# Two convolutions and the end of propagation, re-staged from pairs of super-blocks to single super-blocks

## The edit

`node_pass` is replaced by `node_steps`, for the same three stages. All loops are written out, and waits are on constants. One super-block is taken at a time, with the gathers, flips and spreads of the next one issued inside its step. Three sums that VectorE made become second terms of a matmul: state plus gathered sums (before W), the skip in gcn2 (`center2`), and the state times 1.1 in appnp_end (`grown`). gcn1's two multiplications work in place on a bank and ScalarE copies the result out (`keep_v`). gcn2's spread takes the maximum instead of masking and adding. A flip takes the two halves in one 128x128 transpose, four per super-block in place of eight. Loads, gathers included, have four buffers in gcn1 and appnp_end, two in gcn2. Stores of rows and totals are issued by ScalarE. In the core below the helpers that only wrap an instruction are left out, as is the part for the kind "attend", which nothing calls.

```diff
+def node_steps(kind, direction, tab_in, tab_out, tot_in, tot_out, x_in, x_out, skip=None, layer=0, B_res=None):
+    gcn1, gcn2, last_, attend = (kind == k for k in ("gcn1", "gcn2", "appnp_end", "attend"))
+    normed, signed = not gcn1, gcn1 or last_
+    idx_all = idx_src_gl if direction == "R" else idx_src_gf
+    hs = halves(direction)
...
+    DEPTH = 2 if gcn2 else 4
...
+    stores = ["xkept"] + (["totkept"] if tot_out is not None else []) + (["kept"] if tab_out is not None else [])
+    with stage(counts, dmas, stores) as (block, S, sbt, pst):
+        deep = lambda n, dt=f32: sbt(n, [P, DEPTH, SUP], dt)
+        two = lambda n, dt=f32: sbt(n, [P, 2, SUP], dt)
+        G = sbt("G", [P, DEPTH, QJ, 2, D])
+        K, TOT, X = deep("K", bf16), deep("TOT"), deep("X")
+        AG, XO, ST = two("AG"), two("XO"), two("ST")
+        R = deep("R") if not attend else None
+        XS = deep("XS") if skip else None
+        AT = deep("AT") if last_ else None
+        grown = sbt("grown", [P, P]) if last_ else None
+        Y, SD = (sbt("Y", [P, SUP]), sbt("SD", [P, SUP])) if normed else (None, None)
+        MG = sbt("MG", [P, SUP]) if gcn2 else None
+        SR = sbt("SR", [P, 2, 2 * QJ, D]) if not attend else None
+        psT = [pst(f"psT{s}") for s in range(2)]
+        if gcn1:
+            psMs = [[pst(f"psM{s}{h}") for h in range(2)] for s in range(2)]
+            psV = [pst(f"psV{h}") for h in range(2)]
+        else:
+            psM, psG, psV = ([pst(f"{n}{h}") for h in range(2)] for n in ("psM", "psG", "psV"))
...
+        def wait(eng, name, n, i):
+
+            if n >= 0:
+                eng.wait_ge(S[name], md(n, i))
...
+
+            for n in range(NS):
+                d, o, p = n % DEPTH, n - DEPTH, place(n)
+                wait(sp, "agg_d", o, 1)
+                if attend:
+                    wait(sp, "scanned", o, 1)
+                kp = P if attend else D
+                sp.dma_start(K[0:kp, d, :], spread(mask_dram[direction], p, kp)).then_inc(lands("maskl", n), 16)
+                sp.dma_start(TOT[low, d, :], sup(totT[tot_in], p)).then_inc(lands("tot", n), 16)
+                wait(sp, x_used, o, 1)
+                sp.dma_start(X[:, d, :], sup(st[x_in], p)).then_inc(lands("state", n), 16)
+                if not attend:
+                    r = "ndst" if last_ else "dis"
+                    wait(sp, r_used, o, 1)
+                    sp.dma_start(R[0:D, d, :], spread(rows[r + "_d"], p, D)).then_inc(lands("row", n), 16)
+                    sp.dma_start(R[D:P, d, :], spread(rows[r + "_s"], p, D)).then_inc(lands("row", n), 16)
+                if skip:
+                    wait(sp, "cent", o, 1)
+                    sp.dma_start(XS[:, d, :], sup(st[skip], p)).then_inc(lands("skipped", n), 16)
+                if o >= 0:
+                    x_store(o)
+                if last_:
+                    if n == 0:
+                        sp.wait_ge(S["carry_ok"], 1 + CREDIT)
+                    wait(sp, "msg_mm", o, 1)
+                    sp.dma_start(AT[0:EDGE_DIM, d, :], sup(attrT, p)).then_inc(lands("attr", n), 16)
+                if gcn2:
+                    wait(sp, "msg", o, 1)
+                    sp.dma_start(TOT[D:P, d, :], spread(rows["nsrc_s"], p, D)).then_inc(lands("nsrc", n), 16)
+                if not attend:
+                    wait(sp, "scanned", o, 1)
+                    sp.dma_start(K[D:P, d, :], spread(mask_dram[direction], p, D)).then_inc(lands("maskw", n), 16)
+            for n in range(NS - DEPTH, NS):
+                x_store(n)
...
+        @block.gpsimd
+        def _(pool):
+            for n in range(NS):
+                r = rows_of(place(n))
+                if n == 0:
+                    pool.wait_ge(S["carry_ok"], 1 + CREDIT)
+                if n >= DEPTH:
+                    pool.wait_ge(S["flipped"], n - DEPTH + 1 + CREDIT)
+                for h in range(2):
+                    for j in range(QJ):
+                        c = (place(n) * 2 + h) * QJ + j
+                        nc.gpsimd.indirect_dma_start(
+                            out=G[0:r, n % DEPTH, j, h, :], out_offset=None, in_=tab[tab_in][:, :],
+                            in_offset=bass.IndirectOffsetOnAxis(ap=idx_all[0:r, c:c + 1], axis=0),
+                        ).then_inc(gathered(n), 16)
...
+            def flips(n):
+                pe.wait_ge(gathered(n), 32 * QJ * (n // DEPTH + 1))
+                wait(pe, "agg_s", n - 2, 1)
+                if gcn2 and n >= 2:
+                    pe.wait_ge(S["b_read"], n - 2 + 1 + CREDIT)
+                for j in range(QJ):
+                    last = nc.tensor.transpose(psT[n % 2][:].rearrange("f (p j) -> f j p", j=QJ)[:, j, :],
+                                               G[:, n % DEPTH, j, :, :].rearrange("p h d -> p (h d)"), ident[:])
+                last.then_inc(S["flipped"], 1)
+
+            def mm(n, i):
+                h = hs[i]
+                if gcn1:
+                    wait(pe, "v0", n, i)
+                    wait(pe, "scanned", n - 2, i)
+                else:
+                    landed(pe, "state", n)
+                    wait(pe, "relu", n - 1, i)
+                    if gcn2:
+                        wait(pe, "read", n - 2, i)
+                wait(pe, "agg_d", n, i)
+                wait(pe, "agg_s", n, i)
+                w1, w2 = {"gcn1": (W1b[:], W1b[:]), "gcn2": (W2b[:], W2b[:])}.get(
+                    kind, (Wu1[:, layer, :], Wu2[:, layer, :]))
+                nc.tensor.matmul(bank(n, h)[:], w1, X[:, n % DEPTH, cols(h)], start=True, stop=False)
+                nc.tensor.matmul(bank(n, h)[:], w2, AG[:, n % 2, cols(h)], start=False, stop=True).then_inc(S["mm"], 1)
+
+            def skip_mm(n, i):
+                h = hs[i]
+                landed(pe, "state" if last_ else "skipped", n)
+                wait(pe, "x", n - 1, i)
+                w, t = {"appnp_end": (grown, X), "gcn2": (center2, XS), "attend": (center, XS)}[kind]
+                nc.tensor.matmul(psG[h][:], w[:], t[:, n % DEPTH, cols(h)], start=True, stop=False)
+
+            def centre(n, i):
+                h = hs[i]
+                wait(pe, "y" if last_ else "relu", n, i)
+                nc.tensor.matmul(psG[h][:], center[:], Y[:, cols(h)], start=False, stop=True).then_inc(S["cent"], 1)
+
+            def variance(n, i):
+                h = hs[i]
+                wait(pe, "sq", n, i)
+                wait(pe, "scanned" if attend else "ln", n - 1, i)
...
+            def backs(n, i):
+                h = hs[i]
+                wait(pe, "scanned", n, i)
+                if not last_:
+                    wait(pe, "read", n - 1, i)
+                if gcn2:
+                    wait(pe, "relu", min(n + 1, NS - 1), i)
+                o = psV[h] if gcn1 else psM[h]
+                for j in range(QJ):
+                    last = nc.tensor.transpose(
+                        o[:, j * D:(j + 1) * D],
+                        ST[D:P, n % 2, cols(h)].rearrange("f (p j) -> f j p", j=QJ)[:, j, :], ident[D:P, D:P])
...
+            pe.wait_ge(S["carry_ok"], 1 + CREDIT)
+            flips(0)
+            if not last_:
+                both(mm, 0)
+            if normed:
+                both(skip_mm, 0)
+            for n in range(NS + 1):
+                now, more = n < NS, n + 1 < NS
+                if gcn1:
+                    if n > 0:
+                        backs(n - 1, 1)
+                    if more:
+                        flips(n + 1)
+                        mm(n + 1, 0)
+                    if now:
+                        backs(n, 0)
+                    if more:
+                        mm(n + 1, 1)
+                if gcn2:
+                    if more:
+                        flips(n + 1)
+                    if now:
+                        both(centre, n)
+                        both(variance, n)
+                    if n > 0:
+                        both(backs, n - 1)
+                    if more:
+                        both(mm, n + 1)
+                    if now:
+                        both(b_flips, n)
+                    if more:
+                        both(skip_mm, n + 1)
+                if last_:
+                    if n > 0:
+                        backs(n - 1, 1)
+                    if now:
+                        both(centre, n)
+                        both(variance, n)
+                    if more:
+                        flips(n + 1)
+                    if now:
+                        both(attr_mm, n)
+                        both(msg_mm, n)
+                    if more:
+                        both(skip_mm, n + 1)
+                    if now:
+                        backs(n, 0)
...
+            def agg_copy(n, i):
+                h = hs[i]
+                act.wait_ge(S["flipped"], n + 1 + CREDIT)
+                wait(act, ag_used, n - 2, i)
+                nc.scalar.copy(AG[D:P, n % 2, cols(h)], psT[n % 2][h * D:(h + 1) * D, :]).then_inc(S["agg_s"], 1)
...
+            def keep_v(n, i):
```

(147 more changed lines are left out.)

584 lines of the change are left out of this document (191 added, 393 removed).

## The program it belongs to

```python
def _gcn_conv(x, W, b, src, dst, norm):
    h = x @ W
    msgs = h[src] * norm[:, None]
    out = jax.ops.segment_sum(msgs, dst, num_segments=x.shape[0])
    return out + b
...
h = jax.nn.relu(_gcn_conv(x, W1, b1, src, dst, norm))
h = jax.nn.relu(_gcn_conv(h, W2, b2, src, dst, norm))
return h + identity
...
for _ in range(K_LAYERS):
    msg = (h * norm_src[:, None])[src]
    agg = jax.ops.segment_sum(msg, dst, num_segments=n)
    h = (1.0 - ALPHA) * (agg * norm_dst[:, None]) + ALPHA * h0
...
x = _layernorm(x + _L0_gnn_ref(x, edge_index, L0_gnn_W1, L0_gnn_b1, L0_gnn_W2, L0_gnn_b2), axis=-1)
x = _layernorm(x + _L1_gnn_ref(x, src, dst), axis=-1)
```

## The kernel as it stood

| | before |
|---|---|
| median of 3 runs | 10573.76 us |
| the profiled execution, its own time | 10583.76 us |
| its span in the profile | 10582.0 us |
| busy PE / DVE / ACT / POOL, of the span | 67% / 57% / 38% / 69% |
| moved by DMA | 1415.83 MB, mean 134 GB/s |
| gcn1, from about 1235 to 1895 us | 660 us |
| gcn2, from about 1895 to 2615 us | 720 us |
| appnp_end, from about 7375 to 8055 us | 680 us |
| second update (`step_pass`), from about 8680 to 9240 us | 560 us |

### One profiled run, no edit

How to read it: one execution, slowest core, us unless ns; L and a number is a source line. 1 busy time by engine, 2 the same in 40 slices (tenths; PEclk the granted TensorE clock), 3 DMA queues, 4 the chain that set the end, 5 groups by cost and what they waited for, 6 DMA issues and landing times. The chain is left out here.

```text
span 10582.0 us, 157976 instructions
## 1 busy us (share of the span) xinstructions
PE 7116.8 (67%) x25992; PEld 4415.7 (42%) x25992; DVE 6007.6 (57%) x9104; ACT 4035.7 (38%) x8299; POOL 7249.8 (69%) x7212
## 2 busy tenths in 40 slices
PE   6823344666767676767676767653777888777798
PEld 3412222343444454545454545442433434333476
DVE  6723588787445444544454445443775444455698
ACT  3511122455333333333333333320554434355566
POOL 5767787565777677767776777777665767655466
PEclk9955566777777677767776767655888999999765
DMA  6676677787222222222222222233776767677532
GB/s 104 119 96 120 158 218 212 214 236 206 75 72 76 70 77 71 77 70 77 71 76 70 77 70 77 72 97 95 211 216 191 221 202 229 207 228 226 164 118 88
DMA packets 1147387, 1415.83 MB, mean 134 GB/s; under 512 B 533184, under 2 KB 780334, under 8 KB 1147115
## 3 DMA queue, kind: packets, MB, share of 16 engines
q1 hardware_dynamic: 641963, 932.55, 30.4%
q0 software_dynamic: 230208, 229.98, 11.1%
q10 hardware_dynamic: 275056, 251.76, 7.8%
HBM read 886.03 MB, written 560.78 MB: 137 GB/s over the span
## 5 line engine op out<-in xcount | busy, mean ns | idle before, releaser
L916 POOL DMA_INDIRECT G<-tab,idx_src_gl x3600 | 3436.3, 955 | 1325.9 <-issue 1064.0
L949 DVE TENSOR_TENSOR_SCAN ST<-K,ST,psT 64x512 f32<-64x512 bf16 x900 | 1144.1, 1271 | 575.6 <-PE psT L998 519.4
L998 PE MATMUL psT<-ident,M 128*64 128x128 f32 x3600 | 759.7, 367 | 791.7 <-issue 704.9
L1303 POOL DMA_INDIRECT G<-tab,idx_src_gl x800 | 979.3, 1224 | 361.2 <-issue 243.9
L1706 POOL DMA_INDIRECT G<-tab,idx_src_gf x800 | 788.9, 986 | 465.8 <-issue 245.4
L998 PEld LDWEIGHTS psT<-ident,M 128*64 128x64 f32 x3600 | 506.6, 148 | 1022.0 <-issue 933.2
L931 DVE TENSOR_TENSOR M<-G,a_src 128x256 f32<-128x256 f32 x900 | 355.1, 424 | 744.7 <-DMA G<-tab,idx_src_gl 735.7
L1896 DVE TENSOR_TENSOR_SCAN ST<-KW,ST,psG 64x512 f32<-64x512 bf16 (+1 forms) x300 | 384.8, 1283 | 611.1 <-ACT psG L1819 565.4
L1005 PEld LDWEIGHTS psB<-ident,ST 64*128 64x128 f32 x3600 | 499.3, 210 | 430.3 <-issue 430.3
L1005 PE MATMUL psB<-ident,ST 64*128 64x64 f32 x3600 | 635.5, 309 | 58.4 <-issue 58.4
L1303 POOL DMA_INDIRECT G<-tab,idx_src_gf x400 | 468.2, 1170 | 249.2 <-PE psT L1339 128.8
(11 more groups left out here) (287 smaller groups left out, 16837.4 us busy)
## 6 DMA issues: line engine op xcount, KB each, us to landing
tab<-SR ACTq DMA_DIRECT2D x550, 256.0 KB
X<-state_X SPq DMA_DIRECT2D x199, 512.0 KB, 3.6
TOT<-totT SPq DMA_DIRECT2D x300, 256.0 KB, 5.1
G<-tab,idx_src_gl POOLq DMA_INDIRECT x4800
state_X<-XO SPq DMA_DIRECT2D x150, 512.0 KB
K<-maskF SPq DMA_DIRECT2D x450, 128.0 KB
tab<-SR SPq DMA_DIRECT2D x200, 256.0 KB
XS<-state_X SPq DMA_DIRECT2D x100, 512.0 KB, 7.0
```

Source lines behind the costliest of these rows:

```text
L916: nc.gpsimd.indirect_dma_start(out=G[0:r, u, q, :], out_offset=None, in_=tin[:, :], in_offset=bass.IndirectOffsetOnAxis(ap=idx_src_gl[0:r, ...
L949: nc.vector.tensor_tensor_scan(out=ST[:, u, h * HALF:(h + 1) * HALF], data0=K[:, u, h * HALF:(h + 1) * HALF], data1=psT[h][0:D, :], initia ...
L998: last = nc.tensor.transpose(psT[h][0:D, :].rearrange("f (p j) -> f j p", j=QJ)[:, j, :], M[:, h * QJ + j, :], ident[:])
L1303: nc.gpsimd.indirect_dma_start(out=G[0:r, u, q, D:P], out_offset=None, in_=tab[tab_in][:, :], in_offset=bass.IndirectOffsetOnAxis(ap=idx_a ...
```

## Forecast, written ahead of the run

The prediction took DMA at 235 to 240 GB/s to bound the three changed stages, saving 68, 36 and 72 us, together 176 us, hence 10400 us; range 10310 to 10520 us, 8 times in 10.

## Timing with the edit

Run time stayed within half a per cent, down by 0.49%.

The changed kernel takes 10526.38 us (median of 6 runs, 10513.25 to 10536.69) against 10581.35 us (median of 6, 10569.14 to 10584.23) for the kernel before: 55 us less, ratio 0.9951 with a 95% interval of 0.9941 to 0.9961. It is faster, by less than a third of the 176 us that were forecast.

A forecast was written before the change was run, and what follows sets the result against it.

The forecast's parts named there:

- That the three stages hold the difference, and which way it goes: gcn1, gcn2 and appnp_end, 2060 us of the span, get 68, 36 and 72 us shorter; the rest stays.
- VectorE's work: Per stage 100 VectorE sums of about 0.68 us, 68 us, are removed; more in gcn2.
- The gathers: Gathers should get shorter, from 1362 ns in gcn1 to about 1.1 us, with four buffers letting them run ahead.
- Some 200 us in all: VectorE time removed in gcn2, counting the sums, the skip and the masking.
- Added are matmuls and copies on engines with room: In the three stages, the added matmuls and copies fall on engines with room; no time given for them.
- a longer dependency in each step: Each step of the changed stages gets a longer dependency; no time given for it.
- The sum: Stage times of 592, 684 and 608 us from bytes at 235 to 240 GB/s; together 176 us less, hence 10400 us.
- None of them has an engine at its limit: Before the change: GpSimd 510 and VectorE 541 of 660 us in gcn1, VectorE 611 of 720 us in gcn2.
- some 560 us: Time that 400 gathers need at about 1.1 us each and 0.3 us between them.
- Then DMA ends the step: DMA bounds the three stages at 235 to 240 GB/s, moving 139, 164 and 143 MB in 592, 684 and 608 us.
- The way to the other side: Non-overlapping gather-to-scan chain: gcn2 steps 15.5 us, 775 us in all, other stages unchanged, 10630 us; slower by over 0.2%: 0.09.

## Review

### Why the prediction was right in direction and wrong in size

**The main cause.** The change made each super-block a closed loop, and TensorE's two-term product stands in it right behind a wait, 2.6 us in gcn2 and 4.7 us in gcn1. In two of three steps of gcn2 TensorE's granted clock falls to its half level in that wait or right behind it; in the longest steps the product then takes 6.3 us, where it takes 3.6 us at full clock. Products that nobody reads, put into the waits of both stages, kept the clock at 0.97 and 0.98 and took the changed kernel from 10526.38 to 10350.83 us: 175.6 us, three times the gain that the change had. A like filler in gcn2 of the kernel before was worth 6 us, against 73 us in the changed one, so in gcn2 this loss came with the change. For gcn1 the trace says the same: before the change its gathers follow each other and wait 1.8 us in 500 for TensorE.

**That the three stages hold the difference, and which way it goes: right.** The propagation between them moved by 3 us and the stages behind them by 8 us. The forecast was -68, -36 and -72 us for gcn1, gcn2 and appnp_end; measured were -37, +68 and -86 us.

**VectorE's work: right. The gathers: right in size, open in cause.** "Some 200 us in all" were to leave VectorE in gcn2; it went from 629 to 460 us, and in gcn1 from 568 to 507 us. The gathers of gcn1 were to shorten from 1362 to about 1100 ns, because VectorE would run fewer operations beside them; they took 987 ns, and GpSimd's time in the stage fell from 536 to 393 us. When only the sums went back to VectorE, in gcn1 and gcn2, that time rose to 420 us, so the sums explain 27 of the 143 us. In gcn2 the gathers took 1131 ns after 1170, though VectorE lost most there, and 1033 ns with the sums back on it: how busy VectorE is does not by itself set their length. The Trainium skill, "GPSIMD Engine Reference", section "1. Specifications", says that GpSimd shares its SBUF interfaces with VectorE, with contention for VectorE instructions with two SBUF inputs; the numbers of gcn1 agree, those of gcn2 do not follow from it alone, and no run singles out the interface.

**"Added are matmuls and copies on engines with room", and "a longer dependency in each step": the step that failed.** The sum put both at nothing. Room was judged by busy time over the stage. TensorE had 226 us to spare in gcn2, but the added products do not lie in its idle time; they lie on the loop, in front of everything else of the step. The second term cost some 44 us more: with the filler kept and the sum back on VectorE, gcn2 took 708 us in place of 753 us. The two together are more than the miss.

**"None of them has an engine at its limit": wrong in gcn1.** The forecast read GpSimd's busy time, 510 of 660 us. With the 0.3 us gaps between gathers, which it counted a few lines later, the row of the gathers that it quoted (403.2 us busy and 97.2 us between them) fills all of the 500 us. Its estimate for the shortened gathers, "some 560 us", did not enter the sum, and it is what gcn1 took once the clock was held up: 555 us, with gathers that wait for nothing but their issue.

**"Then DMA ends the step", at 235 to 240 GB/s: wrong as a limit.** gcn2 moved only 207 GB/s, with DMA busy 0.68. With the filler, gcn1 ran at 261 GB/s and took 555 us, less than the 592 us that the assumed limit gave. There the rate of the kernel before was what its order asked for, not what DMA could give.

**The way to the other side** named a step of 15.5 us in gcn2 because the chain "no longer overlaps itself". The steps took 15.9 us on the mean, and 14.45 us where the clock stayed up. It was given too little weight, and its strongest part, the clock, was not in it: the clocks of 0.62 to 0.81 stood in the rows that the forecast used and no term used them.

**Luck.** That appnp_end gained about what was forecast (86 against 72 us) does not confirm the forecast's reason. TensorE waits at most 1.4 us there ahead of the message's product, its longest wait for VectorE, and its clock is 0.97, so it has no such loss; DMA moved 232 GB/s, near the assumed limit, but no run tests what ends its step.

**What stays open.** With the filler gcn2 takes 753 us, 4 us less than before the change: a step takes 14.46 us, and the old schedule took 29.1 us for two super-blocks. So at full clock the loop is no shorter than the old schedule. Moving the skip's product into the wait gave 719 us, at the same clock; flipping the source rows ahead of the product gave 745 us with the clock at 0.93; taking the second term away beside the filler gave 708 us. Each shortens the loop; how they add up was not measured, and each of these three was run once.

### What to carry to other kernels

When a schedule is cut to smaller units, write down one step as a loop through the engines, and look at the granted clock of what stands behind TensorE's longest wait. Here it ran at half clock in two of three steps, and as it was on the loop the whole step paid, while the old schedule, with two super-blocks in flight, hid a half clock in gcn2. Put work that must be done anyway into that wait (here the skip's product: 10419.44 us); removing TensorE work can fail to help when it lengthens the wait, as taking the second term away did here. Read an average step, not one: the steps of one stage took 14.45, 16.2 and 17.1 us with the same work. Engine busy times say whether an engine has room in the stage, not whether it has room at that point of the step.

### What the hardware showed that was not expected

In gcn2 each step has the same wait of 2.6 us behind a run of flips of 64 rows. In 33 of 49 steps the granted clock fell to 0.50 (1.2 GHz), in or right behind the wait, and in 15 it did not; in three steps in a row its mean was 1.00, 0.85 and 0.80. With waits of 1.02 and 0.76 us in its place gcn2 had a mean of 0.93. More work made the stage faster (in gcn2 TensorE's busy time rose from 669 to 724 us and the stage fell from 825 to 753 us), and less work did not (the sum taken off TensorE: 10532 us against 10526 us). The Trainium skill, "TensorE: Matmul & The Clock Gate", section "HAM oscillation — how this bites in real kernels", describes a loop whose products start at half clock in every turn because of a wait for data, and advises reordering the loop or padding its products; here the wait is for ScalarE's copy and VectorE's spread, and not every turn is hit (33 of 49 steps of gcn2). On reordering the runs agree: with the skip's product moved into the wait the clock of gcn2 rose from 0.87 to 0.98.
